# Causal attention on one core: first stores together, the last weights in three portions, layer-norm statistics aggregated sixteen tiles at a time

## The chip, the cores and the metric

One core of a Trainium2 chip runs the whole program in one launch. The metric is the device time of an execution in microseconds (us). Five engines work side by side: TensorE (PE, with its weight loads as PEld), VectorE (DVE), ScalarE (ACT), GpSimd (POOL), and SyncE (SP), which here only issues DMAs. Each engine takes its own instructions in order. They meet at semaphores: an instruction adds to one when it is done, another waits until a count is reached. A DMA adds 16.

## What is computed

A chain of six blocks on x, 4 images of 32 x 32 positions with 128 channels, that is 4 x 1024 tokens. Each block adds its result to x:

```python
x = x + conv_attention(group_norm(x))
x = x + local_conv(group_norm(x))
t = x as 4 x 1024 tokens of 128 channels
t = t + linear_attention(layer_norm(t))
t = t + swiglu_experts(layer_norm(t))
t = t + causal_attention(layer_norm(t))   # 4 heads of 32
t = t + gelu_experts(layer_norm(t))
```

The change touches the four layer norms, the causal attention, and the loading of the gelu experts' weights, which runs during the causal attention. In the attention, per image and head, `softmax(q k^T / sqrt(32), causal) v`, then a projection. The layer norm is `(t - mean) / sqrt(var + 1e-5)` over the 128 channels.

## The kernel before

**Layer norm** (`layer_norm`, called four times under the names ln2a, ln2f, ln3a and ln3f). The tokens lie as 32 tiles of 128 tokens x 128 channels. DVE makes bn_stats of 16 tiles (L913: per tile count, mean and a sum of squares for the even and for the odd channels, six numbers), then 16 bn_aggr (L918), one a tile, to mean and variance. ScalarE takes the square root of the 16 variances at once (L959). DVE makes four more bn_stats, then the reciprocal (L922) and the shift, -mean times that (L924); then the other 12 bn_stats, 16 bn_aggr, and the first tiles that DVE normalizes (L929). ScalarE normalizes tiles (L963) as soon as the shift is there; after its first eight tiles and the first transposed group (L968) it takes the second square root. TensorE transposes the normalized tiles (L1003), ScalarE and DVE take them out of PSUM as a high and a low part.

**Causal attention** (`attention3`). A batch is one image: 32 steps, 8 query tiles times 4 heads, in the order of the query tile, so that a step's row of keys grows from 128 to 1024. Step n: scores on TensorE (L1985), the largest on DVE (L2078), exp on ScalarE (L2142), transposes of the probabilities (L2001), copies of these (L2084 on DVE, L2148 on ScalarE), products with the values (L2014). Once for each query tile DVE makes reciprocals of the sums and copies them wide into `inv_wide` (L2092).

q, k and v come from projections in six pieces of 512 columns: k first half, q first half, q second half, k second half, then two of v. ScalarE writes a q or k piece's high half (`high`, L2132), DVE its low half (`low`, L2069), both into a slot of the buffer y; there are two slots, used in turns, so piece p goes into slot p % 2. The slots are then rearranged by heads through HBM: SP stores both halves (`store`, L1916, two DMAs of 256 KB) and waits until they have landed, and later loads a tile in its new layout (`load`, L1904 for k and L1908 for q, four DMAs of 256 KB). Before ScalarE writes piece 2 or a later one it waits for the store that last used the slot:

```python
if p >= 2 or not isinstance(b, int):
    act.wait_ge(stored, b * 4 * 32 + 32 * p - 32)
```

Batch 0's pieces are made before the first step. Those of batch b + 1 are made within batch b, piece p before step 13 + 4p; the four stores and the loads of the first halves run beside the steps. The next k's first half goes into the upper half of y (`next_k`) and POOL copies it into place when batch b's scores are done (L1950).

SP's queue is written out by hand: store 0, load k first half, store 1, load q first half, store 2, load q second half, store 3, load k second half; then all pieces of the last weights; then the stores and loads of batches 1 to 3, the late halves of each as soon as the scores of the batch before are done.

**The last weights** (`Splitting`) are the gate and the two matrices of the gelu experts, nine pieces of up to 128 x 512: one for the gate, four for each matrix. SP loads a piece into one of two stages (L154), POOL makes the high part (L160) and the low part (L162). From the third piece on SP waits until the stage's last piece is split.

Of the kernel before, what the change touches and what calls it, by code (L numbers as in the profile page):

```python
# [14 lines left out]
F32R = mybir.dt.float32r  # L15
# [6 lines left out]
P = 128  # L22
# [20 lines left out]
class Program:  # L43
# [27 lines left out]
    def sb(self, name, shape, dt=F32, ctx=None):  # L71
        return (ctx or self.ctx).enter_context(self.nc.sbuf_tensor(name, shape, dt))
# [64 lines left out]
class Splitting:  # L137
# [9 lines left out]
                self.pieces.append((src[:, some], hi[:, some], lo[:, some]))  # L147
        self.staged, self.split = [k.sem(f"{name}_staged{i}") for i in range(2)], k.sem(name + "_split")

    def load(self, sp):  # L150
        for i, (src, hi, _) in enumerate(self.pieces):
            if i >= 2:
                sp.wait_ge(self.split, 2 * i - 2)
            sp.dma_start(self.stage[i % 2][:, 0:hi.shape[1]], src).then_inc(self.staged[i % 2], 16)  # L154

    def split_loaded(self, pool, g):
        for i, (_, hi, lo) in enumerate(self.pieces):
            src = self.stage[i % 2][:, 0:hi.shape[1]]
# [720 lines left out]
def layer_norm(k, name, xh, xT, natural, router=None):  # L879
# [2 lines left out]
    nc, ps = k.nc, k.psum  # L882
    with ExitStack() as ctx:
        sb = lambda n, *x: k.sb(name + n, *x, ctx=ctx)
        parts, mv, root, inv = sb("parts", [P, TILES, 6]), sb("mv", [P, TILES, 2]), sb("root", [P, TILES]), sb("inv", [P, TILES])
        shift = sb("shift", [P, TILES])
# [14 lines left out]


        HALF, DVE_TILES, ALONE, SCORED = TILES // 2, 2, 2, M // 2 + 1
        k.splits += lo is not None
        halves = [slice(0, HALF), slice(HALF, TILES)]
        with nc.Block() as block:
            @block.vector
            def _(dve):
                v = nc.vector

                def stats(some):
                    for t in some:
                        v.bn_stats(parts[:, t], tiles[:, t]).then_inc(counted, 1)  # L913

                def aggregate(some):
                    for t in some:
                        dve.wait_ge(counted, tiles_before + t + 1)
                        v.bn_aggr(mv[:, t], parts[:, t]).then_inc(agreed, 1)  # L918

                def invert(h):  # L920
                    dve.wait_ge(rooted, 2 * done + h + 1)
                    v.reciprocal(inv[:, halves[h]], root[:, halves[h]]).then_inc(inverted, 1)  # L922
                    dve.wait_ge(inverted, 4 * done + 2 * h + 1)
                    v.scalar_tensor_tensor(shift[:, halves[h]], mv[:, halves[h], 0], -1.0, inv[:, halves[h]], ALU.mult,  # L924
                                           ALU.mult).then_inc(inverted, 1)

                def normalize(m):
                    for t in range(m * B, m * B + DVE_TILES):
                        v.tensor_scalar(xh[:, t], tiles[:, t], mv[:, t, 0:1], inv[:, t:t + 1], ALU.subtract,  # L929
                                        ALU.mult).then_inc(normed_dve, 1)  # L930
# [8 lines left out]
                aggregate(range(HALF))  # L939
# [3 lines left out]
                aggregate(range(HALF, TILES))  # L943
                for m in range(ALONE, M // 2):
                    normalize(m)
                invert(1)
                for m in range(M // 2, M):
                    normalize(m)
                    low(m - M // 2)
                for m in range(M // 2, M):  # L950
                    low(m)

            @block.scalar
            def _(act):
                s = nc.scalar

                def root_of(h):
                    act.wait_ge(agreed, tiles_before + h * HALF + HALF)
                    s.activation(root[:, halves[h]], mv[:, halves[h], 1], ACT.Sqrt, bias=1e-5).then_inc(rooted, 1)  # L959

                def normalize(m):
                    for t in range(m * B + (DVE_TILES if m >= ALONE else 0), m * B + B):
# [848 lines left out]
def attention3(k, xT):  # L1811
# [9 lines left out]
    with ExitStack() as ctx:  # L1821
# [2 lines left out]
        qk = [sb(f"f_{n}", [P, HEADS, N], F32R) for n in "qk"]  # L1824


        slots = [[k.y[:, (2 * slot + low) * 512:(2 * slot + low + 1) * 512] for low in range(2)] for slot in range(2)]
# [10 lines left out]
        names = ("q_loaded", "k_loaded", "late_loaded", "k_copied", "stored", "proj_ready", "hi_taken", "proj_taken", "v_ready", "v_taken", "s_ready", "max_ready", "prob_ready",  # L1838
                 "t_ready4", "t_ready5", "t_taken4", "t_taken5", "o_ready", "wide_ready", "i_ready", "i_taken", "y_taken",
                 "z_ready", "added")  # L1840
        (q_loaded, k_loaded, late_loaded, k_copied, stored, proj_ready, hi_taken, proj_taken, v_ready, v_taken, s_ready, max_ready, prob_ready, t_ready4, t_ready5, t_taken4, t_taken5,
         o_ready, wide_ready, i_ready, i_taken, y_taken, z_ready, added) = (k.sem("f_" + n) for n in names)

        OUT, INV = ps[:, 6, 0:P], ps[:, 7, 0:P]
# [42 lines left out]
        pieces = [(1, 0), (0, 0), (0, 1), (1, 1), (2, 0), (2, 1)]  # L1887

        piece_at = lambda n: (n - 12) // 4 if n >= 12 and n % 4 == 0 and (n - 12) // 4 < PIECES else None
        early_area = lambda p: ps[:, (0, 1, 2, 3, 6, 7)[p]]  # L1890
        area = lambda p: ps[:, 7]
        some_of = lambda i: slice(i * WIDE, i * WIDE + WIDE)

        with nc.Block() as block:
            @block.sync
            def _(sp):
# [15 lines left out]
                def store(b, p):  # L1912
                    w, i = pieces[p]
                    sp.wait_ge(proj_taken, b * PIECES + p + 1)
                    for low in range(2):
                        sp.dma_start(rows_of[w, low][:, some_of(i)], slots[p % 2][low]).then_inc(stored, 16)  # L1916
                    sp.wait_ge(stored, b * 4 * 32 + 32 * p + 32)

                store(0, 0)
                load(1, 0, tile(1, 0), k_loaded)  # L1920
                store(0, 1)
                load(0, 0, tile(0, 0), q_loaded)
                store(0, 2)
                load(0, 1, tile(0, 1), late_loaded)
                store(0, 3)
                load(1, 1, tile(1, 1), late_loaded)
                weights.load(sp)
                for b in range(1, B):
                    sp.wait_ge(late_loaded, b * 128)
                    store(b, 0)  # L1930
                    sp.wait_ge(k_copied, b)
                    load(1, 0, next_k, k_loaded)
                    store(b, 1)
                    sp.wait_ge(s_ready, b * STEPS - STEPS + NARROW)
                    load(0, 0, tile(0, 0), q_loaded)
                    store(b, 2)
                    store(b, 3)
                    sp.wait_ge(s_ready, b * STEPS)
# [12 lines left out]

            @block.tensor
            def _(pe):
# [106 lines left out]
            def _(dve):  # L2060
# [3 lines left out]
                def low(b, p, of):  # L2064
                    w, i = pieces[p]
                    if w < 2:
                        hi, lo = slots[p % 2]
# [55 lines left out]
            def _(act):  # L2123
                s = nc.scalar

                def high(b, p, of):
                    w, i = pieces[p]
                    if w < 2:
                        act.wait_ge(proj_ready, b * PIECES + p + 1)
                        if p >= 2 or not isinstance(b, int):  # L2130
                            act.wait_ge(stored, b * 4 * 32 + 32 * p - 32)
                        s.activation(slots[p % 2][0].bitcast(F32R), of, ACT.Copy,  # L2132
                                     scale=1.0 if w else SCALE).then_inc(hi_taken, 1)

                def batch(b, last):
# [145 lines left out]
```

## Time and profile before

| | |
|---|---|
| median of 3 runs | 1171.51 us (1169.06 to 1171.9) |
| the profiled execution: its time | 1170.33 us |
| its span, first to last instruction | 1168.6 us |
| mean granted TensorE clock | 0.889 of full speed |
| TensorE busy | 923.2 us (79%) |
| DVE busy | 754.0 us (65%) |
| ScalarE busy | 600.0 us (51%) |
| POOL busy | 297.9 us (25%) |

Times within the span are counted from its start. The busy share is a mean over stages with different limits; what a change in one stage is worth is read from that stage. In rows of the timeline the first number is the start, the second the time until the group's last instruction ends; `x16` is a group of 16 instructions that follow each other, and brackets give the idle time before and what ended it. Records of short instructions overlap on DVE, so that the distance of two starts is shorter than a record. "SPq" is SP's queue of DMA issues: its times are those of issuing, not of the transfer.

### The profile page before, as it was taken

How to read it: one execution, taken by the hardware profiler on the slowest of the kernel's cores; microseconds unless marked ns; L12 is line 12 of the kernel's file. 1: busy time of each engine (PE TensorE's matmuls, PEld its weight loads, DVE VectorE, ACT ScalarE, POOL GpSimd, SP SyncE). 2: the span in 40 equal slices, each digit the busy share in tenths (PEclk: the TensorE clock that was granted, in tenths of full speed). 3: DMA queues.
4: the chain of work that ended last, by engine and by line, in shares of the span. 5: the costliest groups of instructions: out<-in, count | busy, mean ns of one | idle time of the engine just before them, and what ended most of it. 6: DMA issues, size and time to landing. Idle time of an engine off the chain costs nothing. (4 is left out here: it accounts for less than half of the span.)

```text
span 1168.6 us, 20869 instructions
## 1 busy us (share of the span) xinstructions
PE 923.2 (79%) x6536; PEld 724.4 (62%) x6538; DVE 754.0 (65%) x1910; ACT 600.0 (51%) x1416; POOL 297.9 (25%) x300
## 2 busy tenths in 40 slices
PE   3499999865464879999951486898989677999998
PEld 3377877753353867888740254656566455777775
DVE  3456766686666844444338464686768755988987
ACT  0044344344423044454435464676758566888885
POOL 1497200042100767777743022000000000000000
PEclk8799999978576579999985698999999778999999
DMA  9704200000002011111133466353530007455430
GB/s 384 287 7 140 73 0 1 1 1 0 1 1 73 0 39 53 49 52 52 50 94 82 103 161 172 73 144 72 144 73 1 1 8 142 90 115 109 92 81 18
DMA packets 48548, 88.70 MB, mean 76 GB/s; under 512 B 6083, under 2 KB 19923, under 8 KB 47209
## 3 DMA queue, kind: packets, MB, share of 16 engines
q1 hardware_dynamic: 43880, 78.52, 25.5%
q0 software_dynamic: 4608, 9.45, 3.0%
q8 instruction: 31, 0.51, 0.2%
q14 instruction: 29, 0.23, 0.1%
HBM read 70.51 MB, written 17.43 MB: 75 GB/s over the span
## 5 line engine op out<-in xcount | busy, mean ns | idle before, releaser
L2142 ACT ACTIVATE f_prob<-psum,f_neg_max 128x128 f32<-128x128 f32 (+7 forms) x128 | 95.3, 745 | 34.8 <-DVE f_neg_max L2078 33.6
L2078 DVE TENSOR_REDUCE f_neg_max<-psum 128x1 f32<-128x128 f32 (+7 forms) x128 | 95.9, 751 | 22.6 <-PE psum L1987 21.9
L2001 PE MATMUL psum<-ident,f_prob 128*128 128x128 f32 x576 | 88.4, 281 | 21.0 <-DVE f_probT L2084 15.4
L1714 ACT ACTIVATE e_hid<-psum,f_b 128x512 f32<-128x512 f32 x128 | 87.7, 690 | 32.0 <-PE psum L90 30.1
L1786 DVE TENSOR_TENSOR e_weighted_lo<-e_weighted,e_weighted_hi 128x512 fp32r<-128x512 f32 x128 | 88.5, 692 | 23.9 <-ACT e_weighted_hi L1720 18.0
L1003 PE MATMUL psum<-ident,y 128*128 128x128 f32 x128 | 33.4, 411 | 84.7 <-ACT y L963 84.0
L1782 DVE TENSOR_TENSOR e_weighted<-e_hid,e_gate_all 128x512 f32<-128x512 f32 x128 | 87.6, 685 | 11.7 <-DMA e_gate_all<-gate_rows 11.7
L1514 DVE TENSOR_TENSOR e_hid<-e_gate,psum 128x342 f32<-128x342 f32 x72 | 36.8, 511 | 80.1 <-ACT e_gate L1468 78.4
L1720 ACT CAST e_weighted_hi<-e_weighted 128x512 fp32r<-128x512 f32 x128 | 78.4, 613 | 9.3 <-DVE e_weighted L1782 9.3
L1003 PEld LDWEIGHTS psum<-ident,y 128*128 128x128 f32 x128 | 21.8, 206 | 96.3 <-ACT y L963 95.7
L2001 PEld LDWEIGHTS psum<-ident,f_prob 128*128 128x128 f32 x576 | 62.9, 142 | 28.0 <-DVE f_probT L2084 17.9
L1985 PE MATMUL psum<-f_k,f_q 128*128 128x512 f32 (+2 forms) x192 | 67.0, 407 | 15.0 <-DMA f_q<-qk_parts 15.0
L1375 POOL DMA_INDIRECT y_rows<-e_y_out,e_scatter_to x72 | 71.0, 986 | 28.7 <-issue 19.8
L1473 ACT COPY e_hidT<-psum 128x128 f32<-128x128 f32 (+1 forms) x216 | 42.7, 271 | 67.7 <-PE psum L1416 67.6
L1371 POOL DMA_INDIRECT e_x_in<-x_rows,e_gather_from x72 | 69.8, 970 | 26.6 <-issue 21.6
L635 ACT ACTIVATE b_prob<-psum,b_neg_max 128x1024 f32<-128x1024 f32 x32 | 35.7, 1114 | 63.9 <-DVE b_neg_max L574 63.9
L1424 PE MATMUL psum<-w,e_hidT 128*128 (+1 forms) x432 | 66.0, 289 | 1.9 <-ACT e_hidT L1473 1.5
L487 PE MATMUL psum<-b_probT,b_val 128*128 128x128 f32 x512 | 62.5, 275 | 0.2 <-ACT b_attT L648 0.2
L1424 PEld LDWEIGHTS psum<-w,e_hidT 128*128 128x128 f32 (+1 forms) x432 | 53.6, 190 | 12.5 <-issue 9.7
L2148 ACT COPY f_probT<-psum 128x384 f32<-128x384 f32 (+3 forms) x96 | 44.2, 460 | 33.1 <-PE psum L2001 32.9
L487 PEld LDWEIGHTS psum<-b_probT,b_val 128*128 128x128 f32 x512 | 59.9, 192 | 1.8 <-issue 1.8
L88 PE MATMUL psum<-e_weighted_hi,f_hi 128*128 128x512 f32 x128 | 52.9, 414 | 8.8 <-DVE e_weighted_lo L1786 8.8
(387 smaller groups left out, 2424.8 us busy)
## 6 DMA issues: line engine op xcount, KB each, us to landing
e_gate_all<-gate_rows SPq DMA_DIRECT2D x16, 1024.0 KB, 11.6
conv_xs<-in_x_rows SPq DMA_DIRECT2D x8, 1152.0 KB, 20.1
qk_parts<-y SPq DMA_DIRECT2D x32, 256.0 KB, 4.2
f_q<-qk_parts SPq DMA_DIRECT2D x32, 256.0 KB, 4.7
f_k<-qk_parts SPq DMA_DIRECT2D x20, 256.0 KB, 6.7
conv_taps<-in_taps SPq DMA_DIRECT2D x8, 512.0 KB, 20.6
y<-qk_parts SPq DMA_DIRECT2D x12, 256.0 KB, 4.8
b_stage<-in_w SPq DMA_DIRECT2D x4, 684.0 KB, 4.0
```

The costliest lines, as they stand in the source:

```text
L487: mm = t.matmul(OUT, val[:, kb], probT[m % 2][:, kb], start=(kb == 0), stop=(kb == 7))
L1371: g.indirect_dma_start(x_in[i % 4][:], None, x_rows, bass.IndirectOffsetOnAxis(gather_from[:, i:i + 1], 0)).then_inc(gathered[i % 4], 16)
L1375: g.indirect_dma_start(y_rows, bass.IndirectOffsetOnAxis(scatter_to[:, i - LAG:i - LAG + 1], 0), y_out[(i - LAG) % 4][:], None).then_inc(s ...
L1424: mm = t.matmul(Y[j % 2], hidT[0:n, c], k.w2[0:n, c, bass.ds(e, 1)].rearrange("p e c -> p (e c)"), start=(c == 0), stop=(c == len(cs) - 1))
L1714: s.activation(hid[n % HID][:], ps[:, n % 4], ACT.Gelu, bias=k.f1_b[:, n:n + 1]).then_inc(hid_taken, 1)
L1720: s.copy(w_hi[n % RING], weighted[n % RING][:]).then_inc(hi_ready, 1)
L1782: v.tensor_tensor(weighted[n % RING][:], hid[n % HID][:], gate_all[parity][:, e], ALU.mult).then_inc(multiplied, 1)
L1786: v.tensor_tensor(w_lo[n % RING], weighted[n % RING][:], w_hi[n % RING].bitcast(F32), ALU.subtract).then_inc(lo_ready, 1)
L1985: t.matmul(into, qk[0][:, h, qi * P:qi * P + P], qk[1][:, h, some], start=True, stop=(keys > lo + 512), skip_group_check=True)
L2001: mm = t.transpose(TR[:, place(n, kb)], prob[n % 4][:, kb * P:kb * P + P], k.ident[:])
L2078: v.tensor_reduce(neg_max[:, n:n + 1], sc(n), AX.X, ALU.max, negate=True).then_inc(max_ready, 1)
L2142: s.activation(prob[n % 4][:, 0:(n // HEADS + 1) * P], sc(n), ACT.Exp, bias=neg_max[:, n:n + 1], accum_out=total[:, n:n + 1]).then_inc(pro ...
```

## The change

Three things. In `attention3` batch 0 gets four slots, one for each q and k piece (the upper half of y, where the next k comes later, is free then); ScalarE waits for no store in batch 0. SP issues stores 0 and 1 one after the other, then waits for the first and loads k, waits for the second and loads q; the same for stores 2 and 3 with the late halves. Two semaphores, one for even and one for odd pieces, take the place of `stored`. The nine pieces of the last weights are loaded and split in three portions: one after batch 0's loads, one each after the late loads that SP issues for batches 1 and 2, and POOL splits each portion in turn with its copies of the next k. In `layer_norm` six instructions over 16 tiles at once take the place of 16 bn_aggr; the square root gets its scale of 1/128.

```diff
-    def load(self, sp):
-        for i, (src, hi, _) in enumerate(self.pieces):
+    def load(self, sp, some=slice(None)):
+        for i, (src, hi, _) in list(enumerate(self.pieces))[some]:
...
-    def split_loaded(self, pool, g):
-        for i, (_, hi, lo) in enumerate(self.pieces):
+    def split_loaded(self, pool, g, some=slice(None)):
+        for i, (_, hi, lo) in list(enumerate(self.pieces))[some]:
...
-                def aggregate(some):
-                    for t in some:
-                        dve.wait_ge(counted, tiles_before + t + 1)
-                        v.bn_aggr(mv[:, t], parts[:, t]).then_inc(agreed, 1)
+                def aggregate(h):
+
+                    some, steps = halves[h], (2 * done + h) * AGREE
+                    dve.wait_ge(counted, tiles_before + some.stop)
+                    v.tensor_tensor(apart[:, some], parts[:, some, 1], parts[:, some, 4], ALU.subtract).then_inc(agreed, 1)
+                    v.tensor_tensor(squares[:, some], parts[:, some, 2], parts[:, some, 5], ALU.add).then_inc(agreed, 1)
+                    v.tensor_tensor(twice[:, some], parts[:, some, 1], parts[:, some, 4], ALU.add).then_inc(agreed, 1)
+                    dve.wait_ge(agreed, steps + 1)
+                    v.scalar_tensor_tensor(apart[:, some], apart[:, some], 32.0, apart[:, some], ALU.mult,
+                                           ALU.mult).then_inc(agreed, 1)
+                    dve.wait_ge(agreed, steps + 4)
+                    v.tensor_tensor(squares[:, some], squares[:, some], apart[:, some], ALU.add).then_inc(agreed, 1)
+                    v.tensor_scalar(mean[:, some], twice[:, some], 0.5, None, ALU.mult).then_inc(agreed, 1)
...
-                    act.wait_ge(agreed, tiles_before + h * HALF + HALF)
-                    s.activation(root[:, halves[h]], mv[:, halves[h], 1], ACT.Sqrt, bias=1e-5).then_inc(rooted, 1)
+                    act.wait_ge(agreed, (2 * done + h) * AGREE + 5)
+                    s.activation(root[:, halves[h]], squares[:, halves[h]], ACT.Sqrt, bias=1e-5,
+                                 scale=1.0 / C).then_inc(rooted, 1)
...
+        slots = [[k.y[:, (2 * slot + low) * 512:(2 * slot + low + 1) * 512] for low in range(2)] for slot in range(4)]
+        slot = lambda b, p: slots[p if isinstance(b, int) and b == 0 else p % 2]
+        some_weights = lambda b: slice(3 * b, 3 * b + 3)
...
                     for low in range(2):
-                        sp.dma_start(rows_of[w, low][:, some_of(i)], slots[p % 2][low]).then_inc(stored, 16)
-                    sp.wait_ge(stored, b * 4 * 32 + 32 * p + 32)
+                        sp.dma_start(rows_of[w, low][:, some_of(i)], slot(b, p)[low]).then_inc(stored[p % 2], 16)
+
+                def wait_stored(b, p):
+                    sp.wait_ge(stored[p % 2], b * 64 + p // 2 * 32 + 32)
 
                 store(0, 0)
+                store(0, 1)
+                wait_stored(0, 0)
                 load(1, 0, tile(1, 0), k_loaded)
-                store(0, 1)
+                wait_stored(0, 1)
                 load(0, 0, tile(0, 0), q_loaded)
                 store(0, 2)
+                store(0, 3)
+                wait_stored(0, 2)
                 load(0, 1, tile(0, 1), late_loaded)
-                store(0, 3)
+                wait_stored(0, 3)
                 load(1, 1, tile(1, 1), late_loaded)
-                weights.load(sp)
+                weights.load(sp, some_weights(0))
                 for b in range(1, B):
...
                     load(1, 1, tile(1, 1), late_loaded)
+                    if b < 3:
+                        weights.load(sp, some_weights(b))
...
-                weights.split_loaded(pool, g)
+                weights.split_loaded(pool, g, some_weights(0))
                 for b in range(1, B):
                     pool.wait_ge(k_loaded, b * 64 + 64)
                     pool.wait_ge(s_ready, b * STEPS)
                     g.tensor_copy(qk[1][:, :, 0:512], next_k).then_inc(k_copied, 1)
+                    if b < 3:
+                        weights.split_loaded(pool, g, some_weights(b))
...
-                        if p >= 2 or not isinstance(b, int):
-                            act.wait_ge(stored, b * 4 * 32 + 32 * p - 32)
-                        s.activation(slots[p % 2][0].bitcast(F32R), of, ACT.Copy,
+                        if not isinstance(b, int):
+
+                            act.wait_ge(stored[p % 2], b * 64 + p // 2 * 32)
+                        s.activation(slot(b, p)[0].bitcast(F32R), of, ACT.Copy,
```

## Rows read from the trace of the kernel before

**Rows 1.** By stretch: us; PE, PEld, DVE, ACT, POOL busy (instructions); PEclk; DMA; GB/s.

```profile
658.60:674.00 15.40, 0.38 (x2) 0.01 (x1) 2.58 (x4) 2.48 (x3) 0.00 (x0) 0.66 0.81 198
702.90:713.70 10.80, 0.26 (x3) 0.10 (x1) 2.02 (x4) 1.29 (x3) 6.37 (x7) 0.73 0.51 143
```

**Rows 2.** Waits of TensorE: us in total, times, longest.

```profile
PE psum L1985 <- DMA f_q<-qk_parts: 15.0, 1, 15.0
```

**Rows 3.** Timeline of SP's queue: start us, us, what it issues.

```profile
655.85 0.81 SPq L1916 DMA_DIRECT2D qk_parts<-y  x2
658.58 1.76 SPq L1904 DMA_DIRECT2D f_k<-qk_parts  x4
660.38 0.91 SPq L1916 DMA_DIRECT2D qk_parts<-y  x2
666.86 1.74 SPq L1908 DMA_DIRECT2D f_q<-qk_parts  x4
...
685.45 21.28 SPq L154 DMA_DIRECT2D f_stage<-in_f  x8
706.85 0.83 SPq L1916 DMA_DIRECT2D qk_parts<-y  x2
...
737.41 1.86 SPq L1904 DMA_DIRECT2D f_k<-qk_parts  x4
760.41 0.81 SPq L1916 DMA_DIRECT2D qk_parts<-y  x2
```

**Rows 4.** Timeline of DVE and ScalarE: two low halves, a high half, steps 20 and 31.

```profile
656.41 0.69 DVE L2069 SCALAR_TENSOR_TENSOR y<-psum,y 128x512 fp32r<-128x512 f32 x1 [0.59 <-ACT y L2132]
687.49 0.69 DVE L2069 SCALAR_TENSOR_TENSOR y<-psum,y 128x512 fp32r<-128x512 f32 x1 [1.20 <-ACT y L2132]
...
711.05 0.60 ACT L2132 ACTIVATE y<-psum 128x512 fp32r<-128x512 f32 x1 [9.64 <-DMA qk_parts<-y]
...
699.43 0.96 DVE L2078 TENSOR_REDUCE f_neg_max<-psum 128x1 f32<-128x768 f32 x1 [0.37 <-PE psum L1987]
735.59 1.23 DVE L2078 TENSOR_REDUCE f_neg_max<-psum 128x1 f32<-128x1024 f32 x1
771.00 0.96 DVE L2078 TENSOR_REDUCE f_neg_max<-psum 128x1 f32<-128x768 f32 x1 [0.35 <-PE psum L1987]
795.68 1.22 DVE L2078 TENSOR_REDUCE f_neg_max<-psum 128x1 f32<-128x1024 f32 x1
```

**Rows 5.** Busy time by stretch as in rows 1, while loads and stores are queued.

```profile
659.60:664.70 5.10, 0.00 (x0) 0.00 (x0) 0.38 (x1) 0.00 (x0) 0.00 (x0) 0.88 0.97 214
664.70:666.20 1.50, 0.00 (x0) 0.00 (x0) 0.00 (x0) 0.00 (x0) 0.00 (x0) 0.50 0.88 309
736.60:746.50 9.90, 8.54 (x147) 6.69 (x146) 3.98 (x10) 4.56 (x8) 0.98 (x1) 1.00 1.01 210
```

**Rows 6.** Timeline of DVE in a layer norm, ln3a.

```profile
630.85 3.19 DVE L913 BATCH_NORM_STATS2 ln3a_parts<-resid 128x6 f32<-128x128 f32 x16 [2.40 <-PEq L1359]
633.96 1.15 DVE L918 BATCH_NORM_AGGREGATE ln3a_mv<-ln3a_parts 128x2 f32<-128x6 f32 x16
635.03 0.84 DVE L913 BATCH_NORM_STATS2 ln3a_parts<-resid 128x6 f32<-128x128 f32 x4
635.78 0.23 DVE L922 RECIPROCAL ln3a_inv<-ln3a_root 128x16 f32<-128x16 f32 x1
636.05 0.17 DVE L924 SCALAR_TENSOR_TENSOR ln3a_shift<-ln3a_mv,ln3a_inv 128x16 f32<-128x16 f32 x1
636.15 2.41 DVE L913 BATCH_NORM_STATS2 ln3a_parts<-resid 128x6 f32<-128x128 f32 x12
```

**Rows 7.** A split on POOL, a copy on DVE, all such copies (min/median/max ns).

```profile
694.85 1.26 POOL L162 TENSOR_TENSOR f_lo<-f_stage,f_hi 128x512 fp32r<-128x512 f32 x1
...
695.34 0.86 DVE L2092 COPY f_inv_wide<-f_inv 128x128 f32<-128x128 f32 x1
...
L2092 DVE COPY f_inv_wide<-f_inv x32: 226/227/858, 680.0 to 914.1; 128x128 f32<-128x128 f32 x32
```

More of the change, by code:

```diff
@@ L884, in layer_norm @@
         sb = lambda n, *x: k.sb(name + n, *x, ctx=ctx)
-        parts, mv, root, inv = sb("parts", [P, TILES, 6]), sb("mv", [P, TILES, 2]), sb("root", [P, TILES]), sb("inv", [P, TILES])
-        shift = sb("shift", [P, TILES])
+        parts, root, inv = sb("parts", [P, TILES, 6]), sb("root", [P, TILES]), sb("inv", [P, TILES])
+        shift, twice, apart, squares, mean = (sb(n, [P, TILES]) for n in ("shift", "twice", "apart", "squares", "mean"))
         counted, agreed, rooted, inverted, normed_act, normed_dve, turned, taken, rest = k.norm_sems
@@ L903, in layer_norm @@
         HALF, DVE_TILES, ALONE, SCORED = TILES // 2, 2, 2, M // 2 + 1
+        AGREE = 6
         k.splits += lo is not None
@@ L923, in invert @@
                     dve.wait_ge(inverted, 4 * done + 2 * h + 1)
-                    v.scalar_tensor_tensor(shift[:, halves[h]], mv[:, halves[h], 0], -1.0, inv[:, halves[h]], ALU.mult,
+                    v.scalar_tensor_tensor(shift[:, halves[h]], twice[:, halves[h]], -0.5, inv[:, halves[h]], ALU.mult,
                                            ALU.mult).then_inc(inverted, 1)
@@ L928, in normalize @@
                     for t in range(m * B, m * B + DVE_TILES):
-                        v.tensor_scalar(xh[:, t], tiles[:, t], mv[:, t, 0:1], inv[:, t:t + 1], ALU.subtract,
+                        v.tensor_scalar(xh[:, t], tiles[:, t], mean[:, t:t + 1], inv[:, t:t + 1], ALU.subtract,
                                         ALU.mult).then_inc(normed_dve, 1)
@@ L938, in _ @@
                 stats(range(HALF))
-                aggregate(range(HALF))
+                aggregate(0)
                 stats(range(HALF, HALF + 4))
@@ L942, in _ @@
                 stats(range(HALF + 4, TILES))
-                aggregate(range(HALF, TILES))
+                aggregate(1)
                 for m in range(ALONE, M // 2):
@@ L1824, in attention3 @@
         qk = [sb(f"f_{n}", [P, HEADS, N], F32R) for n in "qk"]
-        slots = [[k.y[:, (2 * slot + low) * 512:(2 * slot + low + 1) * 512] for low in range(2)] for slot in range(2)]
+        slots = [[k.y[:, (2 * slot + low) * 512:(2 * slot + low + 1) * 512] for low in range(2)] for slot in range(4)]
+        slot = lambda b, p: slots[p if isinstance(b, int) and b == 0 else p % 2]
+        some_weights = lambda b: slice(3 * b, 3 * b + 3)
         next_k = k.y[:, 2048:4096].rearrange("p (h n) -> p h n", h=HEADS)
@@ L1837, in attention3 @@
         weights = Splitting(k, "f_weights", k.split_last, [sb(f"f_stage{i}", [P, 512]) for i in range(2)])
-        names = ("q_loaded", "k_loaded", "late_loaded", "k_copied", "stored", "proj_ready", "hi_taken", "proj_taken", "v_ready", "v_taken", "s_ready", "max_ready", "prob_ready",
+        names = ("q_loaded", "k_loaded", "late_loaded", "k_copied", "stored0", "stored1", "proj_ready", "hi_taken", "proj_taken", "v_ready", "v_taken", "s_ready", "max_ready", "prob_ready",
                  "t_ready4", "t_ready5", "t_taken4", "t_taken5", "o_ready", "wide_ready", "i_ready", "i_taken", "y_taken",
                  "z_ready", "added")
-        (q_loaded, k_loaded, late_loaded, k_copied, stored, proj_ready, hi_taken, proj_taken, v_ready, v_taken, s_ready, max_ready, prob_ready, t_ready4, t_ready5, t_taken4, t_taken5,
+        (q_loaded, k_loaded, late_loaded, k_copied, stored0, stored1, proj_ready, hi_taken, proj_taken, v_ready, v_taken, s_ready, max_ready, prob_ready, t_ready4, t_ready5, t_taken4, t_taken5,
          o_ready, wide_ready, i_ready, i_taken, y_taken, z_ready, added) = (k.sem("f_" + n) for n in names)
@@ L1889, in attention3 @@
         piece_at = lambda n: (n - 12) // 4 if n >= 12 and n % 4 == 0 and (n - 12) // 4 < PIECES else None
+        stored = (stored0, stored1)
         early_area = lambda p: ps[:, (0, 1, 2, 3, 6, 7)[p]]
@@ L1930, in _ @@
                     store(b, 0)
+                    wait_stored(b, 0)
                     sp.wait_ge(k_copied, b)
@@ L1933, in _ @@
                     store(b, 1)
+                    wait_stored(b, 1)
                     sp.wait_ge(s_ready, b * STEPS - STEPS + NARROW)
@@ L1936, in _ @@
                     store(b, 2)
+                    wait_stored(b, 2)
                     store(b, 3)
+                    wait_stored(b, 3)
                     sp.wait_ge(s_ready, b * STEPS)
@@ L2066, in low @@
                     if w < 2:
-                        hi, lo = slots[p % 2]
+                        hi, lo = slot(b, p)
                         dve.wait_ge(hi_taken, b * 4 + p + 1)
```

## The prediction

> **What bounds the kernel now.** The change touches the causal attention and four layer norms. I read the busy time by stretch first: before its first score TensorE stands nearly still from 658.6 to 674.0 us, and again from 702.9 to 713.7 us, busy 0.26 of 10.8 us [rows 1]. The waits say who ends the first: the first score waits 15.0 us for the q tile's DMA [rows 2].
>
> The SP queue shows why [rows 3]. At the head it works in turns: store of piece 0 at 655.85, k load at 658.58, store of piece 1 at 660.38, and only at 666.86, once that store has landed behind the k load, the q load. In the middle it issues the eight f pieces of the last weights, 21.28 us from 685.45, each waiting for POOL to split the one two before; only then, at 706.85, comes the store of piece 0 of the next batch. That piece had been ready since 687.49 + 0.69 = 688.18 [rows 4], so its store is 18.7 us late. ScalarE may not overwrite slot 0 until it has landed; it stands from 711.05 - 9.64 = 701.41, released by a DMA out of y, which is a store [rows 4], and behind it stand DVE, then TensorE.
>
> **Stores together, a slot each.** Two things go: in batch 0 pieces 2 and 3 need no store to land before they are written, and piece 1's store isn't queued behind the k load. New order on SP: store 0 (2 DMAs) at 655.85 as now; store 1 when its piece is ready, at 656.41 + 0.69 = 657.10 [rows 4], so its two issues (0.81 us) end before store 0 lands at 658.58; the k load (4 DMAs) at 658.58 as now; store 1 lands during its 1.76 us of issue, so q follows at 660.4 instead of 666.86. It does not land 6.5 us earlier, since the DMA engines are full. From 659.6 on their share is 0.97 at 214 GB/s, and k and q of the next batch, 2 MB issued back to back, took 9.9 us at share 1.01 and 210 GB/s [rows 5]. k's data began to flow about 1.1 us after its issue (659.7); 9.9 us on, the data of both is in at 669.6. A landing is seen some 0.7 us after the last data (store 1: data until 666.2, seen 666.86 [rows 3, 5]), so the first score starts at 670.3 instead of 674.0. **Gain 3.7 us.** Stores 2 and 3 (4 DMAs, 1 MB) are issued behind q. If the engines mixed them into q, q would wait for 2 x 1.4 us more (a store's data is 1.4 us: the k load's 5.0 us end near 664.7, the store queued behind it ends at 666.2), and the gain is 0.9. I take the first: while k and a store were both queued, the rate was 214 and then 309 GB/s, that is one after the other, not mixed [rows 5]. At most the gain is 4.0.
>
> The other inputs of the first score are early: with no wait for stores, pieces 2 to 5 follow at the 1.25 us that lie between 0 and 1 (655.85 to 657.10) and are done by about 662.
>
> The late q and k halves then go out together at about 672 to 675.5 and are in by about 684, earlier than now. The doubled slots lie in y, in the area of the next k; that load follows the wait for store 3 on SP, so it adds nothing. Two semaphores for one cost nothing: as many waits as before.
>
> **Weights in three portions.** Of nine load DMAs (one gate, eight f) and eighteen POOL instructions, three and six stay in batch 0; as many move behind the late loads of batches 1 and 2. In batch 0 SP issues gate and the first f at about 676. They land behind the late halves, near 684.5; the third waits for the gate's split, a quarter of the size of an f piece's (1.26 us [rows 7]), and SP is free near 686. The store of piece 0 is due at 688.2 - 3.7 = 684.5. It lands by 690 to 691 (706.85 to 711.05 is 4.2 us [rows 3, 4]); ScalarE needs it at 701.4 - 3.7 = 697.7. The middle stall is gone. Its price I take by comparing batches, as that holds the restart after the idle time too (the granted clock is 0.73 on average in the stall, between the levels of 1.2 and 2.4 GHz [rows 1]). From step 20 to step 31 batch 0 took 735.59 - 699.43 = 36.16 us, batch 1 795.68 - 771.00 = 24.68, the same work without the stall [rows 4]. **Gain 11.5 us.** Bounds: 9.6, the wait alone, and 11.5 with a little more, if batch 0 could outrun batch 1, for which no row speaks.
>
> Where do the moved portions land? In batch 1 SP has issued its late loads by 737.41 + 1.86 = 739.27 [rows 3]; the two f pieces land behind them near 748, POOL's queue has just done the next k's copy, and the third piece goes out near 750. Queued behind it on SP is the store due at 760.41 [rows 3]: 10 us to spare. Batch 2 is the same 60 us later. All splits are done long before the last norm. So this costs nothing on the queues.
>
> On DVE it may. While POOL subtracted (1.26 us from 694.85), a DVE copy of inv_wide, SBUF to SBUF, took 0.86 us; the usual is 0.227 [rows 7]. Only one of 32 copies met a split, because the last four splits ran in the stall. With three splits in each of three batches I expect about one meeting again: net 0. At most two in a portion: 5 more x 0.63 = 3.2 us.
>
> **Norms.** Sixteen bn_aggr take DVE from 633.96 to 635.03, 1.07 us [rows 6]. In their place come six instructions of 128x16. The nearest row is the 128x16 scalar_tensor_tensor: 0.17 us long, the next instruction starts 0.10 after it, and a dependent one starts about 0.04 after the end of what it needs (reciprocal 635.78 + 0.23, then 636.05) [rows 6]. The last bn_stats ends at 634.04, so: three independent ones start at 634.08, .18, .28; the product at .38, ending .55; the sum at .59, the mean at .69; the next bn_stats at 634.79. That is 0.24 us sooner. The square root on ScalarE comes sooner too, but the reciprocal stands behind four bn_stats on DVE either way. What follows the first half on ScalarE begins 0.24 sooner; the second half's gain lies mostly beside ScalarE's work, which holds the second root back. Four norms: **gain 1.0 us**. Bounds: all gone, 4 x 1.07 = 4.3; or six in series at the 0.27 from reciprocal to its dependent, 1.62 us from 634.08, a loss of 0.67 x 4 = 2.7.
>
> The Trainium skill, page "VectorE: DVE Perf Modes", section "The DRAIN you can't avoid", says that the next op does not start until the pipe has emptied, which speaks against a few dependent small ops; by it six of them would take 6 x 0.17 = 1.0 us, the norms would gain nothing, and the sum would be 1155.1. The row has the next instruction 0.10 us after a start, so I keep the 0.24.
>
> **Sum.** 3.7 + 11.5 + 1.0 = 16.2 us off the profiled execution's 1170.33 (span 1168.6): **1154.1 us**. That execution is 1.2 us under the median of the runs, 1171.51, which themselves differ by 2.8. About 0.3% or 3.5 us is what can be told from no change.
>
> **Rivals.**
> 1. *q shares the engines with stores 2 and 3.* Head gain 0.9 instead of 3.7: 1156.9. For it: all three are in flight at once. Against: the two rates in [rows 5]. Chance 0.14.
> 2. *POOL's splits meet DVE's copies in batches 1 and 2*, 3.2 us: 1157.3. For it: the 0.86 us copy [rows 7], and the moved splits now run beside busy engines. Against: only eight copies come in a batch (32 in four [rows 7]), and DVE isn't the last wait at each. Chance 0.12. The Trainium skill, "GPSIMD Engine Reference", section "Key points", says that GpSimd shares its SBUF interfaces with VectorE and contends with instructions in a 2-port mode or with two SBUF inputs; the trace agrees for this one copy (0.86 against 0.227 us).
> 3. *The middle stall stays*: SP reaches the store late for another reason, such as the third piece waiting for POOL. Then only head and norms gain: 1165.6, or 1168.4 with rival 1, which can't be told from no change. Against: SP's time from 685.45 to 706.85 is all weights [rows 3]. Chance 0.06, half of it within 0.3%.
> 4. *Slower: a portion holds SP in batches 1 and 2.* Place: the third piece's load, ahead of the store due at 760.41. If both batches stall as batch 0 did, 2 x 11.5 replaces one: 1154.1 + 23.0 = 1177.1. It decides once a store is over 9 us late (688.2 + 4.2 against ScalarE's stop at 701.4), so three pieces would have to take from 739.3 to 769.4, 30 us. Eight took 21.28 [rows 3]. Chance 0.02.
>
> **Chances and range.** The forecast has 0.66; its own range is 1152 to 1156.5. Low end: norms at their full 4.3 give 1150.8, and a little from the head's 4.0. High end: rivals 1 and 2 together 1160.1, with the norms at no gain 1161. Range 1150.5 to 1161, leaving out rivals 3 and 4 and the norms' worst end on top of others. Faster by over 0.3%: 0.95; within: 0.03; slower: 0.02.
>
> **What would show it.** Right: SP's q load at about 660.4 less the little the earlier norms gave, the first score 11 to 12 us after store 0's landing rather than 15.4; no ScalarE wait for a store over 1 us; in batch 0 a time from step 20 to 31 near 24.7 us; f pieces in three groups; six short DVE instructions of 0.7 us where sixteen were. Rival 1 shows in a first score near 673 with q landing beside the stores; rival 2 in several inv_wide copies over 0.6 us; rivals 3 and 4 in late stores on SP behind weight loads. The prediction is wrong if batch 0 from step 20 on is still over 30 us long.

## The result and the profile after

The changed kernel took 1156.48 us, the median of four runs (1154.88 to 1158.47), against 1170.28 us (1168.83 to 1171.9) for the kernel before, run beside it. The ratio is 0.9883, with a 95% interval of 0.9858 to 0.9907: 13.8 us faster. The profiled execution took 1155.52 us, with a span of 1153.8.

SP's queue in the changed kernel (start, us, what it issues; the answer to [rows 3]):

```profile
653.66 2.10 SPq L1932 DMA_DIRECT2D qk_parts<-y  x4
656.47 1.79 SPq L1920 DMA_DIRECT2D f_k<-qk_parts  x4
658.30 1.85 SPq L1924 DMA_DIRECT2D f_q<-qk_parts  x4
660.19 1.85 SPq L1932 DMA_DIRECT2D qk_parts<-y  x4
...
674.16 10.61 SPq L154 DMA_DIRECT2D f_stage<-in_f  x2
684.88 0.94 SPq L1932 DMA_DIRECT2D qk_parts<-y  x2
...
724.47 11.94 SPq L154 DMA_DIRECT2D f_stage<-in_f  x3
746.18 0.80 SPq L1932 DMA_DIRECT2D qk_parts<-y  x2
```

The order is the one that the diff says. Stores 0 and 1 are one group, q follows k at once, and the store of the next batch's piece 0 goes out at 684.88 instead of 706.85. In the second portion (724.47) the three weight pieces hold SP until 736.4, ten microseconds before the store that is queued behind them.

The first score on TensorE, then steps 0, 12, 20 and 31 of batch 0 and steps 0 and 20 of batch 1 on DVE (the answers to [rows 2] and [rows 4]):

```profile
669.08 0.58 PE L2015 MATMUL psum<-f_k,f_q 128*128 128x256 f32 x1 [12.17 <-DMA f_q<-qk_parts]
...
669.82 0.29 DVE L2108 TENSOR_REDUCE f_neg_max<-psum 128x1 f32<-128x128 f32 x1 [11.75 <-PE psum L2017]
681.66 0.69 DVE L2108 TENSOR_REDUCE f_neg_max<-psum 128x1 f32<-128x512 f32 x1 [0.39 <-PE psum L2017]
696.06 0.96 DVE L2108 TENSOR_REDUCE f_neg_max<-psum 128x1 f32<-128x768 f32 x1 [0.29 <-PE psum L2017]
720.75 1.22 DVE L2108 TENSOR_REDUCE f_neg_max<-psum 128x1 f32<-128x1024 f32 x1
732.97 0.48 DVE L2108 TENSOR_REDUCE f_neg_max<-psum 128x1 f32<-128x128 f32 x2
756.76 0.96 DVE L2108 TENSOR_REDUCE f_neg_max<-psum 128x1 f32<-128x768 f32 x1 [0.34 <-PE psum L2017]
```

Read as distances, these give a ledger of the profiled pair. The marks of the same names in the kernel before that are not in its rows come from the same view of it.

| stretch | before, us | after, us | difference |
|---|---|---|---|
| start to the first bn_stats of ln2a (nothing changed there) | 298.70 | 297.12 | -1.58 |
| from there to the issue of store 0 (three norms and two blocks) | 357.15 | 356.54 | -0.61 |
| store 0 to the first score | 18.15 | 15.42 | -2.73 |
| batch 0: first score to step 20 | 25.43 | 26.98 | +1.55 |
| batch 0: step 20 to 31 | 36.16 | 24.69 | -11.47 |
| batch 1: step 0 to 20 | 23.19 | 23.79 | +0.60 |
| batch 2: step 0 to 20 | 23.18 | 23.73 | +0.55 |
| the rest, to the first bn_stats of ln3f | 138.86 | 138.79 | -0.07 |
| from there to the end | 247.78 | 246.74 | -1.04 |

Sum -14.8, the difference of the spans. The first line is no work of the change; in the eight kernels tried later that mark lies between 297.5 and 299.4. So the pair is likely to overstate the gain by about 1.6 us, and the medians' 13.8 are the better figure.

The norm of ln3a on DVE (the answer to [rows 6]):

```profile
628.94 3.19 DVE L915 BATCH_NORM_STATS2 ln3a_parts<-resid 128x6 f32<-128x128 f32 x16 [2.39 <-PEq L1371]
632.16 0.18 DVE L921 TENSOR_TENSOR ln3a_apart<-ln3a_parts 128x16 f32<-128x16 f32 x1
632.27 0.18 DVE L922 TENSOR_TENSOR ln3a_squares<-ln3a_parts 128x16 f32<-128x16 f32 x1
632.36 0.18 DVE L923 TENSOR_TENSOR ln3a_twice<-ln3a_parts 128x16 f32<-128x16 f32 x1
632.46 0.17 DVE L925 SCALAR_TENSOR_TENSOR ln3a_apart<-ln3a_apart 128x16 f32<-128x16 f32 x1
632.66 0.17 DVE L928 TENSOR_TENSOR ln3a_squares<-ln3a_squares,ln3a_apart 128x16 f32<-128x16 f32 x1
632.75 0.17 DVE L929 TENSOR_SCALAR ln3a_mean<-ln3a_twice 128x16 f32<-128x16 f32 x1
632.83 0.86 DVE L915 BATCH_NORM_STATS2 ln3a_parts<-resid 128x6 f32<-128x128 f32 x4
633.61 0.23 DVE L933 RECIPROCAL ln3a_inv<-ln3a_root 128x16 f32<-128x16 f32 x1
633.87 0.17 DVE L935 SCALAR_TENSOR_TENSOR ln3a_shift<-ln3a_twice,ln3a_inv 128x16 f32<-128x16 f32 x1
```

Six instructions stand where sixteen were, independent ones 0.10 us apart and dependent ones 0.20. From the first bn_stats to the shift it is 4.93 us; before it was 636.05 - 630.85 = 5.20 [rows 6].

Three lines of the ledger went the wrong way: the first steps of batches 0, 1 and 2. For batch 0, first the marks of the kernel before (the first score, steps 0 and 12):

```profile
674.00 0.57 PE L1985 MATMUL psum<-f_k,f_q 128*128 128x256 f32 x1 [15.02 <-DMA f_q<-qk_parts]
...
674.75 0.29 DVE L2078 TENSOR_REDUCE f_neg_max<-psum 128x1 f32<-128x128 f32 x1 [5.30 <-PE psum L1987]
685.13 0.69 DVE L2078 TENSOR_REDUCE f_neg_max<-psum 128x1 f32<-128x512 f32 x1 [0.39 <-PE psum L1987]
```

Then busy time by stretch around the restart of TensorE, first the kernel before, then the changed one (columns as in [rows 1]):

```profile
674.00:677.00 3.00, 3.00 (x14) 2.72 (x14) 0.58 (x2) 1.01 (x5) 0.00 (x0) 0.50 0.37 111
678.00:684.00 6.00, 5.65 (x46) 4.20 (x46) 5.47 (x18) 5.18 (x22) 0.00 (x0) 1.00 0.75 185
```

```profile
669.00:678.00 9.00, 8.08 (x38) 6.80 (x38) 4.09 (x14) 5.27 (x19) 0.00 (x0) 0.50 0.95 226
679.00:684.00 5.00, 4.67 (x48) 2.93 (x40) 3.39 (x9) 4.16 (x15) 0.34 (x2) 1.00 0.67 144
```

Both kernels restart at a granted clock of 0.50 (1.2 GHz). Before, the full 2.4 GHz came back some 3 us after the first score; in the changed kernel only some 9.5 us after it. Steps 0 to 12 took 11.84 us (681.66 - 669.82) instead of 10.38 (685.13 - 674.75).

For batches 1 and 2 the rows to look at are DVE's copies of `inv_wide` and POOL's splits in the changed kernel (the answer to [rows 7]). The first pair below lies in batch 0, the other two in batch 1; two more copies of 0.68 and 0.50 us follow in batch 2:

```profile
685.41 0.98 DVE L2122 COPY f_inv_wide<-f_inv 128x128 f32<-128x128 f32 x1
737.30 0.74 DVE L2122 COPY f_inv_wide<-f_inv 128x128 f32<-128x128 f32 x1
740.60 0.50 DVE L2122 COPY f_inv_wide<-f_inv 128x128 f32<-128x128 f32 x1
```

```profile
685.04 1.26 POOL L162 TENSOR_TENSOR f_lo<-f_stage,f_hi 128x512 fp32r<-128x512 f32 x1
736.69 1.27 POOL L162 TENSOR_TENSOR f_lo<-f_stage,f_hi 128x512 fp32r<-128x512 f32 x1
739.74 1.28 POOL L162 TENSOR_TENSOR f_lo<-f_stage,f_hi 128x512 fp32r<-128x512 f32 x1
```

Each long copy starts within a subtraction on POOL and ends about 0.08 us after it: 685.41 + 0.98 = 686.39 against 686.30, 738.04 against 737.96, 741.10 against 741.02. Five copies are long, where one was before; that one too ended 0.09 us after its subtraction (695.34 + 0.86 against 694.85 + 1.26 [rows 7]).

### The profile page after: what moved, and what is told of

It reads as the page before. It is cut to its first block and busy times, and to the rows that moved or that the text cites. A ratio compares the mean times of both kernels' runs of the same rounds, so it can differ in the third digit from the quotient of the medians.

```text
span 1153.8 us, 20788 instructions
## 1 busy us (share of the span) xinstructions
PE 921.3 (80%) x6537; PEld 722.6 (63%) x6538; DVE 752.6 (65%) x1830; ACT 600.1 (52%) x1416; POOL 297.4 (26%) x300
## 5 line engine op out<-in xcount | busy, mean ns | idle before, releaser
L2114 DVE COPY f_probT<-psum 128x384 f32<-128x384 f32 (+3 forms) x96 | 54.6, 569 | 8.2 <-PE psum L2031 8.2
```

## Experiments

Each starts from the changed kernel. Runs scatter by a few microseconds, part of it ahead of anything that changed, so small differences are read from the stretches of the profiled executions and the whole from the runs.

**All weights in one portion.**

```diff
-                weights.load(sp, some_weights(0))
+                weights.load(sp)
...
-                    if b < 3:
-                        weights.load(sp, some_weights(b))
```

(and the same on POOL)

> The changed kernel with its weights not split in portions: all nine pieces go behind batch 0's loads again; stores and norms stay changed. Theory (SP's hold by the weights made the middle stall): SP issues the third piece only after the gate's split, near 684.4, and six more at 2.66 us each, so the store of piece 0 of batch 1 comes near 701 and lands near 705, while ScalarE needs it near 698: steps 20 to 31 of batch 0 take 31 to 34 us instead of 24.7, and the whole is 6 to 9 us slower than the changed kernel, less 1.2 us because batches 1 and 2 then have no splits (their steps 0 to 20 at 23.2 instead of 23.8 us). Rival (the stall came from something else that the change also moved, such as the slots): steps 20 to 31 stay near 24.7.

Measured: 1164.0 us (1161.29 to 1164.2), ratio to the kernel before 0.9942 (0.9924 to 0.996). The median is 7.5 us above the changed kernel's; of this 5.4 us show between store 0 and the first bn_stats of ln3f (258.80 us against 253.40). Its profile, SP's queue, ScalarE's wait, steps 20 and 31:

```profile
677.12 24.89 SPq L154 DMA_DIRECT2D f_stage<-in_f  x8
702.13 0.84 SPq L1932 DMA_DIRECT2D qk_parts<-y  x2
...
706.33 0.60 ACT L2159 ACTIVATE y<-psum 128x512 fp32r<-128x512 f32 x1 [5.56 <-DMA qk_parts<-y]
...
698.79 0.96 DVE L2104 TENSOR_REDUCE f_neg_max<-psum 128x1 f32<-128x768 f32 x1 [0.37 <-PE psum L2013]
730.26 1.22 DVE L2104 TENSOR_REDUCE f_neg_max<-psum 128x1 f32<-128x1024 f32 x1
```

Steps 20 to 31 take 31.47 us instead of 24.69, and steps 0 to 20 of batches 1 and 2 take 23.16 and 23.15. The middle stall is SP's hold by the weights: with the new head and slots in place, it comes back when the portions alone are undone. It comes back by 6.8 us and not by 11.5. With the new head SP begins with the f pieces 21.67 us before step 20 (698.79 - 677.12), where it began 13.98 us before it in the kernel before (699.43 - 685.45 [rows 3, 4]), and ScalarE waits 5.56 us for the store instead of 9.64. So part of the stall goes with the head and the slots, and the 11.5 us can't be put down to the portions alone.

**SP's old order at the head, four slots kept.**

```diff
                 store(0, 0)
-                store(0, 1)
                 wait_stored(0, 0)
                 load(1, 0, tile(1, 0), k_loaded)
+                store(0, 1)
                 wait_stored(0, 1)
                 load(0, 0, tile(0, 0), q_loaded)
```

(and the same by turns for stores 2 and 3)

> The changed kernel with SP's old order at the head (store 0, wait, load k, store 1, wait, load q, and so on by turns); the four slots, the portions and the norms stay changed. Theory (the order on SP is what brought the first score forward): from the issue of store 0 to the first score 18.1 us again instead of 15.4, the whole about 2.7 us slower. Rival (the slots did it, as ScalarE and DVE no longer wait for stores): 15.4 stays.

Measured: 1158.93 us (1157.83 to 1160.09), ratio 0.9906 (0.989 to 0.9923). From the issue of store 0 (655.74) to the first score:

```profile
673.65 0.58 PE L2015 MATMUL psum<-f_k,f_q 128*128 128x256 f32 x1 [14.88 <-DMA f_q<-qk_parts]
...
684.77 0.69 DVE L2108 TENSOR_REDUCE f_neg_max<-psum 128x1 f32<-128x512 f32 x1 [0.39 <-PE psum L2017]
```

That is 17.91 us: the order on SP is worth 2.49 of the 2.73 us to the first score, the slots little. But the late restart also brought the clock back sooner after it, and steps 0 to 12 took 10.37. From store 0 to step 12 it is 684.77 - 655.74 = 29.03 us, against 681.66 - 653.66 = 28.00 in the changed kernel. Of the 2.49 us some 1.0 is left at step 12, and 0.6 at the first bn_stats of ln3f (253.98 us from store 0 against 253.40), though the medians differ by 2.45. Steps 20 to 31 take 24.68 us, so with the portions the middle stall is gone under the old order as well.

**Stores 2 and 3 only after q has landed.**

```diff
                 load(0, 0, tile(0, 0), q_loaded)
+                sp.wait_ge(q_loaded, 64)
                 store(0, 2)
```

> The changed kernel, but SP issues stores 2 and 3 only once the q load has landed. Theory (some of the stores' data goes ahead of the last of q's on some of the DMA engines, and that is why the first score came 1.0 us later than forecast): from the issue of store 0 to the first score 14.4 to 14.7 us instead of 15.4. Rival (nothing is mixed; 1.2 us from the last data to the first score is simply what a landing takes here): 15.4 stays. Either way the late halves come some 2 us later, which step 16 does not need; the whole is 0 to 1 us faster by the theory, the same by the rival.

Measured: 1155.98 us (1154.72 to 1159.13), ratio 0.9878 (0.9861 to 0.9894). From store 0 (655.80) to the first score (671.29) 15.49 us: my theory fell, holding stores 2 and 3 back gains q nothing. Busy time by stretch while k and q flow and after them:

```profile
659.80:670.00 10.20, 0.00 (x0) 0.00 (x0) 0.32 (x1) 0.00 (x0) 0.00 (x0) 0.68 0.98 205
670.00:671.20 1.20, 0.00 (x0) 0.00 (x0) 0.00 (x0) 0.00 (x0) 0.00 (x0) 0.50 0.02 5
```

With nothing else queued, the engines are all but done at 670.0, and SP's next store, which waits for q, is issued at 671.18. This load's landing is seen 1.2 us after its data, not 0.7 as with store 1 in the kernel before [rows 3, 5].

**Portions at the ends of the batches.**

```diff
                     wait_stored(b, 3)
+                    weights.load(sp, some_weights(b - 1))
                     sp.wait_ge(s_ready, b * STEPS)
...
+                    weights.split_loaded(pool, g, some_weights(b - 1))
                     pool.wait_ge(k_loaded, b * 64 + 64)
```

(and the three portions of the changed kernel taken out)

> The changed kernel with each portion of weights moved to the end of a batch: SP loads it behind the store of piece 3, and POOL splits it before it copies the next k. There the wide copies on DVE are 9 us apart instead of 3. Theory (splits on POOL that meet these copies cost 0.6 us in each of batches 1 and 2 and 0.7 in batch 0): steps 12 to 20 of batch 0 take 13.7 instead of 14.4 us, steps 0 to 20 of batch 1 23.2 instead of 23.8, at most one copy over 0.3 us in a batch's tail; the whole 1 to 2 us faster. Rival (the lengthened copies lie beside other work): steps take as long as in the changed kernel. Another (the portion holds SP at the end of a batch): the late halves are issued later than the last score, and the next batch starts late.

Measured: 1156.34 us (1155.59 to 1160.12), ratio 0.9895 (0.9874 to 0.9916): by the runs, no different from the changed kernel. All copies of `inv_wide` in its profile (min/median/max ns):

```profile
L2118 DVE COPY f_inv_wide<-f_inv x32: 226/227/230, 677.1 to 899.9; 128x128 f32<-128x128 f32 x32
```

No copy is long any more. Steps 12 to 20 of batch 0 take 13.70 us (14.40 in the changed kernel), steps 0 to 20 of batches 1 and 2 23.19 and 23.17 (23.79 and 23.73). From store 0 to the first bn_stats of ln3f it is 251.41 us against 253.40. So the meetings cost about 1.9 us in the changed kernel's attention (0.70 + 0.60 + 0.56), and the runs can't show it: their scatter is larger. This run moves the weights' loads together with the splits; the run with another instruction on POOL, below, leaves the loads in place.

**TensorE kept busy in the wait for q.** The 48 matmuls are extra work whose results nobody reads.

```diff
                     project(0, p, early_area(p))
+                for _ in range(48):
+                    t.matmul(ps[:, 4], k.w_v.hi[:], xT.hi[:, 0:WIDE], start=True, stop=True)
                 pe.wait_ge(proj_taken, PIECES)
```

> The changed kernel with 48 matmuls of 128x512 more, behind the projections of batch 0, into a bank that is free then; nobody uses their results. They keep TensorE busy for some 10 to 11 of the 12.2 us in which it waits for q. Theory (steps 0 to 12 of batch 0 take 11.8 us instead of 9.5 because TensorE restarts at the low clock and is granted the high one only 9 us later): the granted clock stays 1.00 in the wait and after it, steps 0 to 12 take 9.5 us, the whole is 2 to 2.4 us faster than the changed kernel. Rival (these steps are slow because the late halves' loads and the splits run beside them): they stay at 11.8. Slower if the matmuls end after q has landed, which they do if they start at the low clock: then the issue of store 0 to the first score takes over 15.4 us.

Measured: 1154.58 us (1153.37 to 1155.24), ratio 0.9872 (0.9857 to 0.9887). The wait, then the first steps, and steps 0 and 12:

```profile
658.30:670.00 11.70, 11.00 (x49) 8.79 (x47) 1.29 (x3) 0.68 (x1) 0.00 (x0) 1.00 0.93 221
670.00:680.00 10.00, 8.15 (x69) 6.06 (x69) 7.03 (x22) 7.83 (x29) 0.00 (x0) 1.00 0.96 239
```

```profile
671.04 0.54 DVE L2110 TENSOR_REDUCE f_neg_max<-psum 128x1 f32<-128x128 f32 x2 [11.45 <-PE psum L2017]
680.38 0.69 DVE L2110 TENSOR_REDUCE f_neg_max<-psum 128x1 f32<-128x512 f32 x1 [0.39 <-PE psum L2017]
```

The clock stays 1.00, steps 0 to 12 take 9.34 us instead of 11.84, and the DMA share beside them is 0.96: the loads were not what slowed these steps. Store 0 to the first score is 15.38 us, so the matmuls delay nothing here. From store 0 to the first bn_stats of ln3f it is 249.72 us, 3.7 less than in the changed kernel; the median is 1.9 us lower, but the intervals overlap.

**POOL's second instruction with one input**, the low part left out as said.

```diff
-            g.tensor_tensor(lo, src, hi.bitcast(F32), ALU.subtract).then_inc(self.split, 1)
+            g.tensor_scalar(lo, src, 0.0, None, ALU.mult).then_inc(self.split, 1)
```

> The changed kernel with POOL's second instruction of a split, the subtraction of two tiles, replaced by one of the same size with one tile as input (source times zero), so the low part of the last weights is left out (zero). Theory by the Trainium skill (GpSimd and VectorE contend where an instruction has two inputs in SBUF or a 2-port mode): if it is POOL's second input that holds the wide copies up, they all take 0.23 us. Rival (any access of POOL beside a 2-port copy on DVE does): some copies in batches 0 to 2 still take 0.5 us or more. If POOL's instruction gets much shorter than 1.27 us, fewer copies meet it, which would have to be kept apart from the theory.

Measured: one run, 1154.95 us. Two meetings of the two in its profile:

```profile
685.15 1.49 POOL L162 TENSOR_SCALAR f_lo<-f_stage 128x512 fp32r<-128x512 f32 x1
685.71 0.23 DVE L2122 COPY f_inv_wide<-f_inv 128x128 f32<-128x128 f32 x1
...
736.66 1.49 POOL L162 TENSOR_SCALAR f_lo<-f_stage 128x512 fp32r<-128x512 f32 x1
736.92 0.43 DVE L2122 COPY f_inv_wide<-f_inv 128x128 f32<-128x128 f32 x1
```

Four copies in batches 1 and 2 are still long, 0.43 to 0.51 us, so a second input on POOL is not needed for the contention, and the rival stands. The contention changes its form. Two copies, begun 0.21 and 0.26 us into POOL's instruction, ended 0.8 us before it; two, begun 1.06 and 1.07 us into it, ended 0.08 us after it; and a copy of batch 0, the first pair above, began 0.56 us into it and took its usual 0.23. Beside the subtraction every lengthened copy, 19 in the traces of all the kernels here, ended 0.08 to 0.09 us after POOL. Steps 0 to 20 of batches 1 and 2 take 23.49 and 23.47 us: with shorter copies and the loads where they were, the cost halves (23.79 and 23.73 in the changed kernel, 23.2 without meetings). The Trainium skill, "GPSIMD Engine Reference", section "Key points", names contention with DVE instructions in a 2-port mode or with two SBUF inputs: a condition on DVE's instruction, which my expectation put on POOL's. The long copies (0.43 us and more, against 0.23) agree that there is contention; whether this copy runs in a 2-port mode no run here shows.

**The layer norm of before.** `layer_norm` is put back as a whole (bn_aggr by tile), the rest stays changed:

```diff
-                aggregate(0)
+                aggregate(range(HALF))
```

> The changed kernel with the layer norm of before (16 bn_aggr in each half); stores and portions stay changed. Theory: from the first bn_stats of a norm to the shift of the first half 5.20 us instead of 4.93, and of this 0.27 us for each of four norms about 1.1 us are seen in the whole, which is at the edge of what the runs can tell. Rival (the norms are held by ScalarE and TensorE so that a sooner shift is lost again): the distance from the first bn_stats of ln3a to the issue of store 0 is the same in both, near 24.7 us.

Measured: 1159.67 us (1158.72 to 1160.6), ratio 0.9911 (0.9896 to 0.9926). First bn_stats to shift is 5.20 us in ln3a (632.44 to 637.64); from the first bn_stats of ln3a to store 0 it is 657.44 - 632.44 = 25.00 us, against 653.66 - 628.94 = 24.72. The 0.28 us are kept to the end of that norm. The medians differ by 3.2 us, more than four times 0.28 can make. The two profiles differ by 5.0 us: 2.32 ahead of ln2a (299.44 us here), 0.40 from ln2a to ln2f, 0.78 from there to ln3a, 0.28 from ln3a to store 0, 0.11 from there to ln3f, and 1.11 from ln3f on. Only the 0.40 and the 0.28 are near what a norm can give; the rest isn't explained.

**Late portions and busy TensorE together.** Both edits as above.

> The changed kernel with the portions at the ends of the batches (as in e4) and the 48 matmuls in the wait for q (as in e5). Theory: both gains add, steps 0 to 20 of batch 0 take 23.2 us, as those of batches 1 and 2; from the issue of store 0 to the first bn_stats of the last norm 249 to 249.5 us instead of 253.4 in the changed kernel and 265.0 in the kernel before, the whole 3.5 to 4.5 us faster than the changed kernel. Rival (the clock is no part of it, or the matmuls end too late): no faster than e4, 251.4.

Measured: 1154.98 us (1152.3 to 1159.12), ratio 0.9883 (0.9862 to 0.9904), the same as the changed kernel's. Store 0 to the first bn_stats of ln3f is 249.76 us, 3.6 less than in the changed kernel, and steps 0 to 20 of batch 0 take 23.03. In this execution store 0 to the first score took 16.36 us, 0.9 more than anywhere else with the new order, and TensorE waited the last 2.2 us of it for q; in both kernels with the 48 matmuls SP's four issues of the k load took 2.9 us instead of 1.8. Why is open. So the attention is shorter by its stretches, and the runs don't tell this kernel from the changed one.

## Why the prediction was right, and where it was wrong

**The middle stall** (forecast -11.5 us) came out at -11.47. The mechanism was SP's hold by the weights, as the first experiment shows, and the price by comparing batches held because it had the restart in it. The 11.5 us belong to the whole change, though, and not to the portions alone as the prediction has it: with the new head and slots in place the portions were worth 6.8 of them.

**The norms** (forecast -1.0 in all, 0.24 each). The chain came to 0.27 to the shift. Of three norms ahead of store 0, ln2a and ln3a kept it (0.31 us to the first bn_stats of ln2f, 0.28 to store 0), ln2f's was not seen behind the experts, a stretch of 293 us. From ln3a to store 0 it is 24.60 to 24.75 us in all eight kernels with the new norm and 25.00 in both with the old. From ln3f to the end it is 246.7 to 248.0 us in the eight and 247.8 and 247.9 in the two, so the fourth norm's gain can't be told: some 0.6 of the 1.0 us is shown. The rule that each op waits for an empty pipe (the Trainium skill, "VectorE: DVE Perf Modes", section "The DRAIN you can't avoid") would have given next to nothing. The same paragraph adds that a next op that is not held starts earlier; the trace agrees with that: independent ops of 0.18 us start 0.10 apart, and a dependent one 0.20 after what it needs.

**The head** (forecast -3.7, first score 14.5 us after store 0) was mis-sized: -2.73, 15.42. The order of the data was right, k then q without a gap, and the stores behind them take no time from q; rival 1 is refuted by the third experiment. The term that failed is the landing: I took 0.7 us from a store, and this load took 1.2. Of the rest, about 0.3 us is the flow of the two (10.2 us instead of 9.9) and 0.15 k's start (4.0 us after store 0 instead of 3.85), all read in the third experiment. The sign that I gave, 11 to 12 us from store 0's landing to the first score, was missed with 12.6 (669.08 - 656.47).

**The steps after the restart** are the step that was missing. The prediction priced the restart at the low clock for the middle stall, where it goes away, and took it as unchanged at the head. It wasn't: TensorE stayed at 1.2 GHz for about 9.5 us after the first score instead of 3, and that gave back 1.46 us, over half of the head's gain. The fifth experiment shows that it is the clock. What decides how soon it is granted again stays open; all six kernels without the extra matmuls that restarted early behaved like the changed one (full clock 8.6 to 9.6 us after the first score, 11.7 to 11.8 us for steps 0 to 12), and the one with the old order like the kernel before.

**The moved splits** (forecast net 0, one meeting) cost 1.15 us in batches 1 and 2, with five long copies instead of one: rival 2, at about a third of its price. I had counted meetings by chance. But POOL splits the moved portions at the start of a batch, 1 to 8 us into it in both batches, where two copies are only 3.3 us apart.

**The sum** of 16.2 us was 1.4 us too good against the profiled pair and 2.4 against the medians. The misses are larger, head 1.0, clock 1.5, copies 1.2; in the profiled pair 1.6 us in a stretch ahead of the change and some 0.7 in the last block hid part of them. That the median, 1156.48 us, lies just within the forecast's own range (to 1156.5) is partly luck: 16.2 less the 3.7 us of misses, an estimate from the stretches, would give 1157.8.

## What to carry to other kernels

Look for work with no deadline (here weights for a later block) that is issued in one piece on a queue with deadlines behind it: splitting it into portions ended a stall that had cost 11.5 us of a batch, and undoing only that lost 5.4 us in the attention, without an instruction more. When a transfer is brought forward, the time that it saves is bounded by the bytes that must still flow first, and an engine that then restarts sooner may restart slower; measure from the start of the wait to a step well behind the restart. Place moved work by what runs beside it on the engine that it slows: at the ends of the batches, where copies are further apart, the same splits lengthened no copy in one kernel and two by 0.1 us in another (0.36 and 0.31 us, in the kernel with both edits).

## What the hardware showed that I had not expected

A DVE copy from SBUF to SBUF of 0.23 us that starts well within a two-input instruction on POOL lasts until 0.08 us after that instruction, 0.98 us in the changed kernel and up to 1.18 us in its variants. Beside one-input instructions it took 0.23 to 0.51 us, by where in the instruction it began. The full clock came back 3 us after a restart in two kernels and 8.6 to 9.6 us after it in the six without extra matmuls that restarted some 2.5 us sooner. Two loads, eight DMAs together, were seen 1.2 us after their data had all but ceased; a store 0.7 us after.
